# Two-layer graph network: beginning reordered, phases interleaved, and the edge group's update bias moved to TensorE

## The diff under test

In the beginning, the first load of x goes ahead of the index lists; a root taken on a constant draws ScalarE's table load forward; the roots of steps -2 and -1 stand after the other work of the step; the lists follow the first normalisation's statistics; the last list work, the counts' stores and the bias split come at step 0 and 1, and the reciprocal of the counts is made in four parts in steps 8 to 11, in a buffer of its own. In the middle, `first_phase_done` is gone: the last edge group (`LAST`) runs earlier than its place in the pipeline (scan at s = TAIL = 98, output product in psT at s = 97), its rows are stored at step 100, the loads and gathers of the second phase wait only for the x1 rows and for the buffers that they overwrite, and the steps -2 and -1 of the second phase stand inside the last steps of the first. The buffers of the second phase are placed anew over those of the first. The edge group's update bias is no longer added by GpSimd to a_xdn but enters as a product of a 3x128 block of ones with the three bfloat16 rows of the bias, ahead of the output product, as was done already for the second layer's bias.

```diff
-        def first_phase_done(eng):
-            eng.wait_ge(N["out"], NP)
-            eng.wait_ge(A["new"], EG)
-            all_landed(eng, n_x1_stored, NP)
-            all_landed(eng, n_out_stored, NP)
-            all_landed(eng, a_stored, EG)
+
+        LAST = EG - 1
+        TAIL = NP
+        RCOUNT_PARTS = TILES
+
+        def t_batch(e):
+            return 2 * e + 3 - (e == LAST)
...
+            def store_x1_edge(e):
+                sp.wait_ge(A["new"], e + 1)
+                sp.dma_start(edge_rows(x1_edge, e), tiles(a_new[e % 2])).then_inc(a_stored[e % 2], 16)
+
+            def second_loads(i):
+                g = i + 3
+                if edge(g):
+                    if edge(g - 4):
+                        sp.wait_ge(B["xb"], g - 4 + 1)
+                        sp.wait_ge(B["xdn"], g - 4 + 1)
+                    sp.wait_ge(a_stored[g % 2], landed(g, 2))
...
+            load_x(0)
             sp.dma_start(dstc[:, :, :], dst_cols).then_inc(lists_in, 16)
             sp.dma_start(srcc[:, :, :], src_cols).then_inc(lists_in, 16)
-            load_x(0)
             sp.dma_start(nextc[:, :, :], next_cols).then_inc(next_in, 16)
-            load_x(1)
             sp.dma_start(dstr, dst_rows).then_inc(rows_in, 16)
             sp.dma_start(prevr, prev_rows).then_inc(rows_in, 16)
-            sp.dma_start(bias_rest[:, 0, :], free_rows[2:3, :]).then_inc(bias_in, 16)
+            load_x(1)
...
+                if s == NP:
+                    sp.wait_ge(L["rcount"], 1 + RCOUNT_PARTS)
                     sp.dma_start(rcount_d, rcount).then_inc(L["rcount_out"], 16)
...
+                if s == 1:
+                    sp.wait_ge(W["dve"], 8)
+                    for r in range(6):
+                        sp.dma_start(msg_upd_rows[r:r + 1, :], msg_upd_parts[:, r % 3, :]).then_inc(W["rows_in"], 16)
+                    sp.wait_ge(L["count"], 3)
+                    sp.dma_start(counts_d[0], counts_hi).then_inc(L["counts_out"], 16)
+                    sp.dma_start(counts_d[1], counts_lo).then_inc(L["counts_out"], 16)
+                    sp.wait_ge(bias_chain, 5)
+                    for r in range(3):
+                        for w in (B2B, UPD_B2):
+                            sp.dma_start(tiles(bias_rows[r:r + 1, w, :]),
+                                         bias_parts[:, r, w:w + 1, :].broadcast_to([1, TILES, P])).then_inc(bias_rows_in, 16)
+                    sp.wait_ge(L["counts_out"], 32)
...
+                if s == TAIL + 1:
+                    store_x1_edge(LAST - 1)
+                if s == TAIL + 2:
+                    store_x1_edge(LAST)
+                    sp.wait_ge(L["rcount_out"], 16)
+                    sp.wait_ge(N["xn"], NP)
+                    sp.wait_ge(N["zb"], NP)
+                    sp.wait_ge(A["xdn"], EG)
+                    sp.wait_ge(A["m_ps"], EG)
+                    for i in range(B_FIRST, 1):
+                        second_loads(i)
...
-            def biased_rows_product(ps, parts, weights, first):
-
-                pe.matmul(ps[:, first * P:(first + TILES) * P], ones3[:, :], bias_rows[:, :], start=True, stop=False)
+            def biased_rows_product(ps, bias, parts, weights, first):
+
+                pe.matmul(ps[:, first * P:(first + TILES) * P], ones3[:, :], bias_rows[:, bias, :], start=True, stop=False)
...
-                if s == -1:
-                    pe.wait_ge(node_w_in, 32)
-                    fold_first()
                 e = k - 1
-                if even and edge(e):
+                if even and edge(e) and e < LAST:
                     pe.wait_ge(A["uT"], e + 1)
                     if pair(s - 3):
                         pe.wait_ge(N["v1T"], s - 3 + 1)
-                    rows_product(psV, [a_uT], upd_W2s, 0, TILES).then_inc(A["o_ps"], 1)
+                    if e == 0:
+                        pe.wait_ge(bias_rows_in, 96)
+                    biased_rows_product(psV, UPD_B2, [a_uT], upd_W2s, 0).then_inc(A["o_ps"], 1)
...
+                    if p == 0:
+                        pe.wait_ge(node_w_in, 32)
                     pair_product(psU, upd_W1s, 0, 0, n_hT[p % 2]).then_inc(N["u_ps"], 1)
+                if s == -1:
+                    fold_first()
                 p = s - 2
                 if pair(p):
                     pe.wait_ge(N["x1n"], p + 1)
                     if pair(p + 3):
                         pe.wait_ge(N["hT"], p + 3 + 1)
+                    if s == TAIL:
+                        pe.wait_ge(A["t"], EG)
...
+                    if s == TAIL - 1:
+                        biased_rows_product(psT, UPD_B2, [a_uT], upd_W2s, 0).then_inc(A["o_ps"], 1)
...
+                if s == TAIL + 1:
+                    pe.wait_ge(N["h1T"], NP)
+                    second(-1)
...
+            pe.wait_ge(N["v1T"], NP)
+            pe.wait_ge(N["v0T"], NP)
+            pe.wait_ge(N["out"], NP)
+            for i in range(0, B_END):
+                second(i)
...
+            act.wait_ge(const_ready, 1)
+            act.activation(first_root[:, :], eps[:, :], ACT.Sqrt, bias=eps[:, :], scale=1.0 / D)
...
+                if s in (-2, -1):
+                    root(s)
+                if s == TAIL + 1:
+                    second(-2)
+                if s == TAIL + 3:
+                    second(-1)
+                if s == -1:
+                    weights(W1as, W1a, second_w_in)
+                    weights(W1bs, W1b, second_w_in)
...
+            def scan(e):
+                dve.wait_ge(a_same_in, landed(e))
+                dve.wait_ge(A["mT"], e + 1)
+                before = 0.0
+                if edge(e - 1):
+                    dve.wait_ge(A["sum"], e - 1 + 1)
+                    before = a_sum[(e - 1) % 2][:, GROUP - 1:GROUP]
+                if edge(e - 2):
+                    dve.wait_ge(A["u_ps"], e - 2 + 1)
+                dve.tensor_tensor_scan(a_sum[e % 2][:, :], a_same[:, :], a_mT[:, :], before, ALU.mult, ALU.add
+                                       ).then_inc(A["sum"], 1)
+
+            def edge_affine(e):
+                dve.wait_ge(S["norms"], t_batch(e) + 3)
+                if edge(e - 2):
+                    dve.wait_ge(a_stored[e % 2], landed(e - 2, 2))
+                affine(t_batch(e), ET, TILES, a_t, a_new[e % 2], A["z"], e + 1, A["zb"])
+
+            def edge_sum(e, o_ps):
+                dve.wait_ge(A["o_ps"], e + 1)
+                if e == LAST:
+                    dve.wait_ge(A["zb"], e)
+                dve.tensor_tensor(a_t[:, :], a_xdn[e % 2][:, :], o_ps, ALU.add).then_inc(A["t"], 1)
...
-                dve.tensor_scalar(count3, count2, 1.0, None, ALU.max).then_inc(L["rcount"], 1)
-                dve.wait_ge(L["rcount"], 1)
-                dve.reciprocal(rcount, count3).then_inc(L["rcount"], 1)
+                dve.tensor_scalar(rcount, count2, 1.0, None, ALU.max).then_inc(L["rcount"], 1)
...
+                if s == TAIL:
+                    scan(LAST)
...
+                if s == TAIL + 1:
+                    edge_affine(LAST)
+                    dve.wait_ge(n_x1_in[(NP - 1) % 4], landed(NP - 1, 4))
+                    last = stats(an, s, X1, PAIR_TILES, n_x1[(NP - 1) % 4])
+                    last.then_inc(S["stats"], 1)
+                    dve.wait_ge(S["stats"], s + 3)
+                    variances(an, s % 2, S["link"], s + 3).then_inc(S["var"], 1)
...
+                if s == TAIL:
+                    edge_sum(LAST, psT[:, 0:GROUP])
+                    dve.wait_ge(A["t"], EG)
+                    last = stats(an, s, ET, TILES, a_t)
...
-                if s == -2:
-                    lists_first()
...
+                if s == -2:
+                    lists_first()
+                    dve.wait_ge(n_x_in[1], landed(1, 4))
+                    last = stats(an, s + 1, X, PAIR_TILES, n_x[1])
...
+                if s == TAIL + 2:
+                    second(-2)
+                    second(-1)
+                if s == 0:
                     lists_third()
-                if s == 0:
                     bias_split()
...
+                if edge(s - 8) and s - 8 < RCOUNT_PARTS:
+                    part = tile(rcount, s - 8)
+                    dve.wait_ge(L["rcount"], 1)
+                    dve.reciprocal(part, part).then_inc(L["rcount"], 1)
...
-                e = k
-                if not even and edge(e):
-                    pool.wait_ge(A["sd_ps"], e + 1)
-                    add_row(a_xdn[e % 2], upd_b2_b, TILES).then_inc(A["hb"], 1)
...
-            first_phase_done(pool)
-            pool.wait_ge(free_in, 16)
+            all_landed(pool, n_x1_stored, NP)
+            all_landed(pool, a_stored, EG)
+            pool.wait_ge(N["xn"], NP)
+            pool.wait_ge(A["xdn"], EG)
```

More of the change, by code:

```diff
@@ L292, in _ @@
                 e = k - 3
[L293 to L318, removed]
+                if s % 2 == 0 and edge(e) and e < LAST - 1:
+                    store_x1_edge(e)
+            for i in range(1, B_END):
+                second_loads(i)
```

(199 more changed lines are left out.)

301 lines of the change are left out of this document (67 added, 234 removed).

## What the kernel has to compute

```python
edge_index = jnp.stack([src, dst])
h = jnp.maximum(_layernorm(x), 0.0)
# layer 0
m = relu(concat([h[src], h[dst], edge_attr]) @ msg_W1 + msg_b1) @ msg_W2 + msg_b2
agg = segment_sum(m, dst, num_segments=100000)
u = relu(concat([h, agg]) @ upd_W1 + upd_b1) @ upd_W2 + upd_b2
x = x + layer_norm(h + u, ln_gamma, ln_beta)
# layer 1
h = jnp.maximum(_layernorm(x), 0.0)
z = relu(concat([h[src], edge_attr]) @ W1a + b1a) @ W1b + b1b
agg = segment_sum(z, dst) / maximum(count(dst), 1.0)
x = x + relu(concat([h, agg, u[0]]) @ W2a + b2a) @ W2b + b2b
```

## Where the time went without the edit

| | before |
|---|---|
| time, median of 3 | 2338.78 us (2334.18 to 2339.32) |
| profiled execution | 2340.09 us, span 2338.3 us |
| TensorE matmuls (PE) busy | 2209.0 us, 94% |
| VectorE (DVE) busy | 1950.4 us, 83% |
| ScalarE (ACT) busy | 1607.0 us, 69% |
| GpSimd (POOL) busy | 1877.9 us, 80% |
| granted clock of TensorE, mean | 0.987 |
| 0 to 60 us | PE busy 23.55 us, clock 0.86 |
| 60 to 120 us | PE busy 48.66 us, clock 0.91 |
| 1724 to 1762 us | PE busy 15.15 us, clock 0.72 |
| GpSimd's additions of the update bias to edge groups (L965, in the helper L941) | 49, 62.3 us, 1271 ns each |

### Its profile

One profiled execution on the slowest core, in us unless ns is written; L12 is line 12 of the kernel. 1 busy time (PEld: TensorE's weight loads), 2 busy tenths in 40 slices (PEclk: granted clock), 3 DMA queues, 4 the chain that ended last, 5 costly groups with the idle time before them and its releaser, 6 DMA issues.

```text
span 2338.3 us, 38040 instructions
## 1 busy us (share of the span) xinstructions
PE 2209.0 (94%) x11138; PEld 1446.2 (62%) x11138; DVE 1950.4 (83%) x7314; ACT 1607.0 (69%) x3092; POOL 1877.9 (80%) x1527
## 2 busy tenths in 40 slices
PE   3899999999999999999999999999968999999997
PEld 2566666666666666666666666666644555555554
DVE  7899999999999999999999999999847677677663
ACT  3688888888888888888888888888833433334332
POOL 5788888888888888888888888888627888888876
PEclk8999999999999999999999999999989999999999
DMA  5546555564655556465555646555444444444441
GB/s 147 142 135 175 165 157 159 163 182 142 175 164 157 159 164 183 140 175 163 157 159 163 183 139 176 163 158 150 126 132 125 140 132 132 134 140 132 133 132 55
DMA packets 185564, 351.16 MB, mean 150 GB/s; under 512 B 37833, under 2 KB 90839, under 8 KB 185358
## 3 DMA queue, kind: packets, MB, share of 16 engines
q1 hardware_dynamic: 131150, 245.61, 31.2%
q0 software_dynamic: 51744, 101.48, 19.9%
q10 hardware_dynamic: 2464, 1.64, 0.2%
HBM read 220.91 MB, written 129.25 MB: 150 GB/s over the span
## 4 chain that ended last, share of the span: by engine, by line
PE 81%; POOL 9%; issue 5%; DVE 2%; ACT 1%; DMA 1%; POOLq 0%; SPq 0%; ACTq 0%; DVEq 0%
PE psD L353 17%; PE psU L331 16%; PE psV L331 16%; PE psT L326 8%; PE psD L344 8%; POOL out L931 4%; POOL room L927 4%; PE psD L331 3%; PE psD L350 3%; PE psU L326 2%; PE psV L451 2%; PE psU L344 2%; PE psV L452 2%; PE psV L344 2%; PE psV L450 1%
## 5 line engine op out<-in xcount | busy, mean ns | idle before, releaser
L531 ACT ACTIVATE room<-room,an_shift,an_rstd 128x128 f32<-128x128 f32 x1568 | 623.1, 483 | 10.1 <-DVE an_shift L691 7.0
L672 DVE BATCH_NORM_STATS2 an_stats<-room 128x6 f32<-128x128 f32 x2352 | 481.4, 277 | 9.3 <-DMA room<-x 5.9
L353 PE MATMUL psD<-W2bs,room 128*128 128x128 f32 x3136 | 402.1, 281 | 0.0
L353 PEld LDWEIGHTS psD<-W2bs,room 128*128 128x128 f32 x3136 | 364.8, 191 | 44.4 <-issue 44.4
L931 POOL DMA_INDIRECT row_map_scratch<-edge_row,rowidx x196 | 294.2, 1501 | 59.7 <-issue 59.7
L326 PEld LDWEIGHTS psT<-ident,room 128*128 128x128 f32 x1960 | 230.4, 142 | 172.0 <-issue 163.4
L927 POOL DMA_INDIRECT src_row<-row_map_scratch,srcc x196 | 286.4, 1461 | 59.7 <-issue 59.7
L326 PE MATMUL psT<-ident,room 128*128 128x128 f32 x1960 | 256.3, 274 | 45.7 <-ACT room L531 25.1
L941 POOL TENSOR_TENSOR room<-room,free_b 128x1024 f32<-128x1024 f32 x98 | 232.2, 2369 | 38.1 <-DVE room L707 23.0
L521 ACT ACTIVATE room<-psT 128x1024 f32<-128x1024 f32 (+1 forms) x294 | 251.3, 873 | 11.2 <-PE psT L326 11.2
L927 POOL DMA_INDIRECT room<-x_scratch,src_row x196 | 197.0, 1005 | 75.8 <-issue 57.0
(11 more groups left out here) (118 smaller groups left out, 3943.9 us busy)
## 6 DMA issues: line engine op xcount, KB each, us to landing
room<-x SPq DMA_DIRECT2D x98, 512.0 KB
room<-x POOLq DMA_DIRECT2D x98, 512.0 KB, 6.3
x_scratch<-room SPq DMA_DIRECT2D x98, 512.0 KB, 3.4
out<-room SPq DMA_DIRECT2D x98, 512.0 KB, 4.2
a_room<-edge_attr_T SPq DMA_DIRECT2D x49, 256.0 KB, 3.5
a_same<-same_scratch SPq DMA_DIRECT2D x49, 256.0 KB, 3.2
x_scratch<-a_room SPq DMA_DIRECT2D x49, 256.0 KB, 4.6
room<-x_scratch SPq DMA_DIRECT2D x49, 256.0 KB, 3.0
```

Of the source, the lines that this page charges most:

```text
L353: last = pe.matmul(tile(ps, j), tile(part, j), weights[:, h, :], start=False, stop=(h == len(parts) - 1 and j == first + TILES - 1))
L531: last = act.activation(tile(dst, j), tile(src, j), func, bias=an.shift[r][:, c:c + 1], scale=an.rstd[r][:, c:c + 1])
L672: last = dve.bn_stats(norms.stats[b % 2][:, first + j, :], tile(src, j))
```

## A guess before measuring

TensorE was taken to set the pace in the first phase's steady state. From 2338.8 us, 1 us was added for the bias product, 9 taken off for the beginning and 18 for the transition: 2313 us, 8 in 10 between 2303 and 2327.

## Measured

The kernel now needs 0.76% less time.

The changed kernel takes 2320.94 us (median of 6, 2318.57 to 2322.88); the kernel before took 2338.99 us in the same runs (median of 6). The ratio is 0.9924, 95% interval 0.9911 to 0.9937: 18 us faster, not the 26 us that the sum gave.

A forecast was written before the change was run, and what follows sets the result against it.

The forecast's parts named there:

- the sum: Whole kernel: 2338.8 + 1 for the bias product - 9 for the beginning - 18 for the transition = 2313 us.
- this term: Transition between the phases: last edge rows stored near 1716 us, phase two's first product near 1742 us, about 18 us saved.
- The beginning: Kernel start: table load, lists and second statistics leave the first normalisation's path, list work the second hidden product's; 9 us saved.
- the first movement: Beginning: first normalisation from 16.34 to near 10 us, moving little by itself, since the second pair's waits for later list work.
- The reciprocal of the counts: Beginning: VectorE's 3.35 us reciprocal, in list work from 30.4 to 37.7 us, leaves the path to the second hidden product.
- The bias product: First phase, TensorE: 0.32 us per edge group, 49 making 15.7 us, each shorter than the gap that follows; about 1 us net.
- a wait of 0.75 us: First phase, TensorE's gap ahead of the transposes into psU, every 34 us; ScalarE is late there; to absorb the bias product.
- GpSimd's relief of 62.3 us: First phase: GpSimd's 62.3 us of additions leave no wait on the path, so they bring nothing.

## Looking back

### Why the prediction was right in its direction and 8 us too hopeful

Steps count from -4, and each has one square root on ScalarE, which marks where a kernel stands; the lead is how much earlier than in the kernel before the same root starts. The main cause of the 18 us gained is that the second phase now starts inside the end of the first. With the phases put apart again and all else kept, the kernel took 2344.8 us in one run, against 2320.9 us, and the stretch from step 97 to the third root of phase two gave 0.2 us of lead in place of 20.4 us (from 2.5 us behind to 17.9 us ahead). The prediction had this term as about 18 us, by the right path (last edge rows stored at 1716 us, measured 1718.2; first product of phase two at 1742 us, measured 1744.3, against 1760.1 before). Counted from the 2.5 us behind, that product is 18.3 us early, which is the forecast. What the prediction left out are the products at the lower level of the clock: the granted clock was 0.72 from 1724 to 1762 us before and 1.00 after, and the first eight matmuls take 3.67 us in place of 5.81 us, which is the other 2.1 us. The last edge group taken early, with the phases apart, gave nothing.

The beginning was forecast as 9 us and gave 9.7 us at step 1. The first normalisation went from 16.3 to 8.2 us and the second pair's hidden product from 42.6 to 30.8 us. As forecast, most of the first movement was lost on the way to the second pair (its root at step -1 was even later, 21.7 against 19.8 us), and the lists' work taken out from between them was what counted.

The reciprocal of the counts was forecast as gone from the path. That is the step that failed most: its four parts of 0.94 us, in steps 8 to 11, cost 6.1 us. They stand right ahead of VectorE's affine stretch (the 16 or more instructions that scale and shift a pair's rows, back to back). GpSimd issues its scatters beside that stretch, and the issue caught there lasts to about the end of the stretch (from 0.3 us ahead of it to 0.9 us behind it): 4.6, 7.2, 4.5 and 6.1 us in the four steps, where the median is 1.0 us (in the kernel before, the longest in the same steps take 2.6 and 3.7 us in turn, and no addition on VectorE waits for GpSimd there). The first of them still costs nearly nothing, but it leaves GpSimd behind: at step 9 the first scatter is issued 2.9 us after the root, at the start of the stretch, and takes 7.2 us. GpSimd's bias addition is then late, the sum on VectorE waits 3.3 us for it, and TensorE 2.9 us a step later. With the parts moved to steps 40 to 43 the loss moved with them (lead 8.8 us at step 40, 2.7 at 46) and the time stayed at 2320.8 us. With the parts in the same steps but in VectorE's wait ahead of that sum, the lead stayed at 8.5 us or more through step 16 and the kernel took 2313.0 us: 8 us less by the medians of two calls, 5.6 us by the ratios to the kernel before.

What the Trainium skill says bears on it: SBUF — State Buffer, "Who interferes with whom", has a VectorE instruction with two SBUF inputs contend with a GpSimd instruction that reads SBUF, and the order of issue decide which of the two is blocked. The affine instructions have two tensors in SBUF as inputs, and the scatter's row numbers lie in SBUF too, so such a conflict is possible; no run here isolates it. And the rule alone does not give what the traces show. One affine instruction takes 0.28 us, while an issue was held for 7.2 us. In the kernel before, a gather's issue at 197.18 us and a scatter's at 198.44 us run inside the stretch and take 0.95 and 1.01 us, while the next scatter's, at 199.75 us, takes 3.69 us. Why an issue lasts so long, and which one is caught, stays open.

The bias product was forecast at 0.32 us per group, all of it hidden in a wait of 0.75 us, 1 us in all. It costs 0.138 us per group (34.227 against 34.089 us), 5.8 us of lead between steps 16 and 97; with the bias back on GpSimd the group took 34.098 us. Both numbers of that term were mis-sized. The price is 0.52 us: 0.32 for the product and 0.20 for the eight matmuls behind it, which take 1.09 us in place of 0.89 us. And the wait could take up only 0.37 us of it. The wait ends when ScalarE has evicted psU. The prediction held that nothing in ScalarE's run waits for the bias product, but that eviction waits for a product that stands behind it on TensorE. In the kernel before ScalarE came to the eviction 0.43 us after that product had ended; once this is used up, 0.38 us of wait stay that nothing can fill. 0.52 less 0.37 is 0.15 us, close to the 0.138 us measured. With the product made twice, the second one (0.21 us) was paid for in full: 0.214 us more per group, and the wait still 0.38 us.

GpSimd's relief of 62.3 us was forecast to bring nothing. In the steady state that holds, but where the stretched scatters put GpSimd on the path it doesn't: with the bias back on GpSimd the group was as fast as before (34.098 us), but 11.2 us instead of 6.1 us were lost at the reciprocal and 3.3 us less gained at the transition, and the time was 2322.1 us, as good as unchanged. The parts of the change hide each other. With the reciprocal placed well, the bias on GpSimd took 2310.3 us and on TensorE 2313.0 us (four runs each, whose ranges do not overlap), so that there the product costs 2.6 us. By its cost in the groups it would be more: at step 97 the kernel without it is 7.2 us ahead. But then, as its trace shows, TensorE waits 2.88 us for the edge rows and runs the last output products at a mean granted clock of 0.66.

The sum of the measured movements: 9.7 at the start less 0.3 by step 9, less 6.1, less 5.8, plus 20.4 is 17.9 us at the third root of phase two. The remaining 1.8 us up to the 19.7 us between the two spans (1.1 lost within phase two, 2.9 gained behind its last root) were not followed up, but part of both is one stretch at the lower clock: it lies ahead of the last root in the changed kernel (16 matmuls at 2262.73 us take 3.35 us, where 1.95 us is usual) and behind it in the kernel before (3.47 us at 2293.99 us).

### What to carry to other kernels

Ask of a wait not only how long it is but what ends it: if that waits in turn for the very engine that you load, only a part of the wait can be filled, here 0.37 us of 0.75. Work moved off the critical path still needs a place: put it where its engine waits, not ahead of a dense stretch beside which another engine issues its DMAs. And undo the parts of a change one by one and in pairs: alone, taking back the bias product showed no difference, since its cost and another part's loss covered each other.

### What the runs showed of the hardware

The issue of an indirect DMA by GpSimd mostly takes 0.95 to 1.0 us. Those that set and read the row map took 1.5 to 4.2 us once in 92 of the 98 steps of the kernel before, and up to 7.18 us in the changed one, where 0.94 us of reciprocal stood ahead of VectorE's affine stretch.

A product of 3 rows in 16 bits, 512 columns wide, takes 0.32 us in the chain between matmuls of 32 bits, and the eight short ones behind it take 0.20 us longer (they then also add to its result; the two were not separated). A second such product right behind the first takes 0.21 us.

The granted clock of TensorE fell behind waits of a few microseconds. In the changed kernel it was 0.55 from 215.0 to 217.2 us, behind a wait of 2.90 us, and the eight transposes at 215.25 us took 1.94 us, where 1.06 us is usual. With the bias on GpSimd and the reciprocal placed well it was 0.66 from 1725 to 1735 us, behind a wait of 2.88 us. Behind the wait of 1.90 us at 1738.00 us in the changed kernel it stayed at 1.00.
